# Shared PSUM bank used later, the last stage begun inside the one before, and another order in the first stage of an attention and feed-forward layer

**Profile.** How to read it: one execution, slowest core, us unless ns; L and a number is a source line. 1 busy time by engine, 2 the same in 40 slices (tenths; PEclk the granted TensorE clock), 3 DMA queues, 4 the chain that set the end, 5 groups by cost and what they waited for, 6 DMA issues and landing times.

```text
span 4109.6 us, 56715 instructions; the slowest of 8 cores (4084.3 to 4109.6 us)
## 1 busy us (share of the span) xinstructions
PE 3627.0 (88%) x17088; PEld 1631.9 (40%) x17088; DVE 1982.2 (48%) x3806; ACT 1218.5 (30%) x2178; POOL 178.6 (4%) x332
## 2 busy tenths in 40 slices
PE   1578888888886899999999999999995999999998
PEld 1233333333332344444444444444442444444444
DVE  4446556555655566666666666666660212011211
ACT  3345555555556222222222232222220000000000
POOL 0000000000000000000000000000000001000000
PEclk9799999999999999999999999999997999999999
DMA  5112122112211655555555555555548858995664
GB/s 155 39 24 39 29 37 45 32 30 39 39 31 33 121 116 124 124 128 134 134 134 116 124 116 122 126 131 134 134 108 279 279 207 278 270 291 209 241 220 149
DMA packets 209795, 526.07 MB, mean 128 GB/s; under 512 B 13408, under 2 KB 142432, under 8 KB 181344
## 3 DMA queue, kind: packets, MB, share of 16 engines
q0 software_dynamic: 45184, 167.79, 22.2%
q1 hardware_dynamic: 154816, 295.72, 21.9%
q10 hardware_dynamic: 9504, 58.92, 4.4%
HBM read 507.71 MB, written 148.90 MB: 160 GB/s over the span
## 4 chain that ended last, share of the span: by engine, by line
PE 70%; DVE 12%; issue 7%; DMA 7%; ACT 3%; DVEq 0%; ACTq 0%; SPq 0%; POOL 0%; POOLq 0%
PE ps_o L749 23%; PE ps_b L653 13%; PE ps_c L653 7%; PE ps_a L653 6%; PE bank_b L507 5%; PE bank_a L507 4%; DMA w_scr<-w2xy 4%; PE bank_c L507 3%; PE bank_o L626 3%; DVE us L1017 2%; PE bank_s L603 2%; DMA ust<-us_scr 2%; PE ps_h L676 1%; PE bank_t L584 1%; DVE hid L1014 1%
## 5 line engine op out<-in xcount | busy, mean ns | idle before, releaser
L749 PE MATMUL ps_o<-w2st,ust 128*128 128x512 f16 x4224 | 916.3, 380 | 41.4 <-DMA ust<-us_scr 41.4
L749 PEld LDWEIGHTS ps_o<-w2st,ust 128*128 128x128 bf16 x4224 | 414.0, 98 | 543.0 <-issue 47.2
L1154 ACT ACTIVATE attn<-bank_s,rk 128x512 bf16<-128x512 f32 (+3 forms) x640 | 396.8, 622 | 388.7 <-PE bank_s L603 246.1
L653 PE MATMUL ps_a<-x,wa 128*128 128x512 f16 x2048 | 486.6, 381 | 24.1 <-DMA wb<-w 24.1
L795 DVE SCALAR_TENSOR_TENSOR cacc<-ps_o,cacc 128x512 f32<-128x512 f32 x192 | 125.3, 687 | 690.4 <-PE ps_o L749 690.2
L927 DVE TENSOR_TENSOR zs<-zs,attn 128x512 bf16<-128x512 bf16 (+3 forms) x640 | 244.6, 382 | 143.2 <-ACT attn L1154 78.7
L653 PEld LDWEIGHTS ps_a<-x,wa 128*128 128x128 f16 x2048 | 198.3, 98 | 263.3 <-issue 31.2
L1290 ACT ACTIVATE w2xy<-ps_h 128x512 f16<-128x512 f32 x256 | 151.5, 599 | 314.5 <-PE ps_h L676 193.2
L653 PE MATMUL ps_b<-s2x,tw 128*128 128x512 f16 x1024 | 242.3, 379 | 0.0
L653 PE MATMUL ps_b<-x,wb 128*128 128x512 f16 x1024 | 242.0, 379 | 0.0
L653 PE MATMUL ps_c<-s1x,tw 128*128 128x512 f16 x1024 | 241.9, 379 | 0.0
(11 more groups left out here) (115 smaller groups left out, 4084.7 us busy)
## 6 DMA issues: line engine op xcount, KB each, us to landing
ust<-us_scr SPq DMA_DIRECT2D x112, 1024.0 KB, 12.2
us_scr<-us SPq DMA_DIRECT2D x64, 896.0 KB, 6.8
w2st<-w_scr ACTq DMA_DIRECT2D x56, 1024.0 KB, 11.2
w_scr<-w2t SPq DMA_DIRECT2D x64, 640.0 KB, 4.5
wa<-w POOLq DMA_DIRECT2D x64, 512.0 KB, 11.8
wb<-w POOLq DMA_DIRECT2D x64, 512.0 KB, 15.7
w2in<-w2p POOLq DMA_DIRECT2D x64, 512.0 KB, 6.5
ust<-so_scr SPq DMA_DIRECT2D x28, 1024.0 KB, 8.2
```

Of the source, the lines that this page charges most:

```text
L653: mm = e.matmul(bank[:], lhs[:, dc * 128:(dc + 1) * 128], xop(x, dc, c), start=(start and dc == 0), stop=(stop and dc == 7), skip_group_ch ...
L749: m = e.matmul(ps_o[tt][:], ust[wr][:, o:o + 128], rhs[:, j * 512:(j + 1) * 512], start=(kb == 0 and j == 0), stop=(kb == KB - 1 and j == 7))
L1154: e.activation(attn[g % 5][:, off:512], bank_s[g % 2][:, off:512], AF.Square, scale=rk[h % 2][:, j:j + 1]).then_inc(ac_g.h, ac_g.up(("sq", ...
```

**Timings so far.**

- time, median of 3 runs: 4107.45 us (4102.59 to 4747.91)
- time of the profiled execution: 4111.16 us
- its span, the slowest of 8 cores: 4109.6 us (cores 4084.3 to 4109.6)
- TensorE matmul busy: 3627.0 us (88%)
- VectorE busy: 1982.2 us (48%)
- ScalarE busy: 1218.5 us (30%)
- DMA: 526.07 MB, mean 128 GB/s
- mean granted TensorE clock, by core: 0.982 to 0.984

**Task.**

```python
def reference(x, Wq, Wk, Wv, Wo, gamma, beta, W1, W2, W3):     # x: 8 x 2048 x 2048, f32
    xn = layernorm(x)
    # linear attention, 16 heads of 128, causal
    q = layernorm_over_head((xn @ Wq.T) * gamma + beta) * 128 ** -0.5
    k = layernorm_over_head((xn @ Wk.T) * gamma + beta)
    v = xn @ Wv.T
    attn = where(causal, (q @ k.T) ** 2, 0)                    # per head
    o = (attn @ v) / (sum(attn, axis=-1) + 1e-5)
    # feed-forward, hidden size 8192
    hidden = fwht(silu(xn @ W1.T) * (xn @ W3.T))               # Walsh-Hadamard over 8192
    return x + o @ Wo.T + hidden @ W2.T
```

**Patch.** Shared bank: `plan_st` places each short matmul two slots (three for `y == 1`) after the end of its product instead of one, and within a slot it comes after `value` instead of before. First stage: two constants, and then x, are loaded by SyncE's queue, the other constants after the fifth tile of x; the first two units of attention weights wait for the x tiles 3 and 7; in each slot VectorE does the shift of the last tile before the statistics of the next, and ScalarE norms and copies the older tiles before it begins the next one's `rstd`. Gate and up to down: buffers are laid in another order, so that some of the down stage's lie over buffers that come free early; three blocks of activations, two of `W2` and two accumulators are loaded once the products that read what lay there are done, and three output tiles of the first block are computed between the last Hadamard matmuls. TensorE no longer waits for the whole stage, but bank by bank.

```diff
 def plan_st():
-    todo = sorted((ends[(s, P_OF_Y[y])] + 1, s, y) for s in range(NS) for y in range(4))
+    todo = sorted((ends[(s, P_OF_Y[y])] + (3 if y == 1 else 2), s, y) for s in range(NS) for y in range(4))
...
-    consts = ((identh, identh_d), (epsc, eps_d), (cmat, cmat_d), (gam, gamma_d), (bet, beta_d),
+    consts = ((epsc, eps_d), (identh, identh_d), (cmat, cmat_d), (gam, gamma_d), (bet, beta_d),
...
-    wfa = [[fsb(f"wa_{m}{i}", [128, 2048], F16) for i in range(2)] for m in range(2)]
-    wfb = [[fsb(f"wb_{m}{i}", [128, 2048], F16) for i in range(2)] for m in range(2)]
+    for i in range(2):
+        for m in range(2):
+            wfa[m][i] = fsb(f"wa_{m}{i}", [128, 2048], F16)
+        for m in range(2):
+            wfb[m][i] = fsb(f"wb_{m}{i}", [128, 2048], F16)
...
-    cacc = [bsb(f"cacc_{i}", [128, 8 * 512], F32) for i in range(4)]
-    ust = [bsb(f"ust_{i}", [128, 2 * 8 * 512], BF16) for i in range(NR)]
-    w2st = [bsb(f"w2st_{i}", [128, 8 * 512], F16) for i in range(NR)]
+    ust_alloc(1)
+    w2st_alloc(0)
+    w2st_alloc(1)
+    cacc_alloc(0)
+    ust_alloc(3)
+    cacc_alloc(3)
+    ust_alloc(2)
+    cacc_alloc(2)
+    ust_alloc(0)
+    w2st_alloc(2)
+    w2st_alloc(3)
+    cacc_alloc(1)
...
 def gpsimd_program(e):
             if u >= 2:
                 e.wait_ge(pe_g.h, pe_g.at(("P", 2 * u - 3, 3)))
+            else:
+                e.wait_ge(q_x[3].h, q_x[3].at(7 if u else 3))
...
+        e.wait_ge(pe_f.h, pe_f.at(("P7", 1, NU - 1, 1)))
+        load_acc(e, 0, 0)
+        e.wait_ge(pe_f.h, pe_f.at(("P5", 1, NU - 1, 1)))
+        load_acc(e, 0, 3)
         ffn_ended(e)
         load_wo(e, 0, 0, 0)
         load_wo(e, 0, 1, 1)
-        load_acc(e, 0, 0)
-        load_acc(e, 0, 3)
         load_acc(e, 0, 2)
...
 def sync_program(e):
+        for dst, src in consts[:2]:
+            e.dma_start(out=dst[:], in_=src).then_inc(q_c0.h, q_c0.up("c"))
         for pos in range(NTT):
+            if pos == 5:
+                for dst, src in consts[2:]:
+                    e.dma_start(out=dst[:], in_=src).then_inc(q_const.h, q_const.up("c"))
...
+                if k == 2 * NU - 1:
+                    e.wait_ge(pe_f.h, pe_f.at(("P1", 1, NU - 1, 1)))
+                    load_us_block(e, 1)
+                    e.wait_ge(pe_f.h, pe_f.at(("P6", 1, NU - 1, 1)))
+                    load_us_block(e, 2)
+                    e.wait_ge(pe_f.h, pe_f.at(("P2", 1, NU - 1, 1)))
+                    load_w2_block(e, 0)
+                    load_w2_block(e, 1)
                 if k > 0:
                     store_us(e, k - 1)
+                if k == 2 * NU - 2:
+                    e.wait_ge(pe_f.h, pe_f.at(("P3", 1, NU - 2, 1)))
+                    for i in range(2):
+                        e.wait_ge(q_us[i].h, q_us[i].at((NU - 3, i)))
+                    e.wait_ge(q_w2o.h, q_w2o.at(2 * NU - 4))
+                    load_us_block(e, 0)
         store_us(e, 2 * NU - 1)
         ffn_ended(e)
-        for w in range(14 * KB):
+        for w in range(3, 14 * KB):
             load_us_block(e, w)
...
 def tensor_program(e):
-        e.wait_ge(q_const.h, q_const.at("c"))
+        e.wait_ge(q_c0.h, q_c0.at("c"))
         tensor_attn(e)
         groups_ended(e)
         tensor_ffn(e)
-        ffn_ended(e)
         tensor_down(e)
...
 def tensor_attn(e):
             if 0 <= g < NSTEP:
                 score(g)
+            if 0 <= g - 3 < NSTEP:
+                value(g - 3)
             if t in ST:
                 shared(ST[t])
-            if 0 <= g - 3 < NSTEP:
-                value(g - 3)
             for s, p, d in GROUPS.get(t, ()):
                 products(s, p, d)
...
 def tensor_ffn(e):
+        for tt in range(2):
+            down_tile(e, 0, tt)
         had(2 * NU - 1, 2)
+        down_tile(e, 0, 2)
         had(2 * NU - 1, 3)
...
+    def bank_free(e, w, tt):
+        if w:
+            qb, n = divmod(w // KB - 1, 7)
+            e.wait_ge(dv_b.h, dv_b.at((qb, n, tt, len(PRODUCTS[n][1]) - 1)))
+            return
+        k = 2 * NU - 1
+        if tt == 0:
+            e.wait_ge(ac_f.h, ac_f.at(("silu", 0, k)))
+        elif tt == 1:
+            e.wait_ge(dv_f.h, dv_f.at(("hid", 0, k)))
+        elif tt < 6:
+            e.wait_ge(dv_f.h, dv_f.at(("c21" if tt < 4 else "c12", tt % 2, k)))
+        else:
+            e.wait_ge(dv_f.h, dv_f.at(("us6" if tt == 6 else "us7", k)))
...
+    def down_tile(e, w, tt):     # the waits and the 8 matmuls of the old loop, for one tile
...
+    def tensor_down(e):
+        for w in range(14 * KB):
             for tt in range(8):
+                if w or tt > 2:
+                    down_tile(e, w, tt)
...
 def vector_attn(e):
+            if 1 <= t <= NTT:
+                shift(t - 1)
             if t < NTT:
                 stats(t)
-            if 1 <= t <= NTT:
-                shift(t - 1)
...
-            if t == 6:
+            if t == 8:
                 w_sums_1(0)
                 w_sums_2(0)
...
 def scalar_program(e):
-        for dst, src in consts:
-            e.dma_start(out=dst[:], in_=src).then_inc(q_const.h, q_const.up("c"))
...
-        for w in range(14 * KB):
+        for w in range(2, 14 * KB):
             if w % KB < KB - 1:
                 load_w2_block(e, w)
...
 def scalar_attn(e):
-            if t < NTT:
-                norm(t)
             if 1 <= t <= NTT:
                 normed(t - 1)
             if 2 <= t < NTT + 2:
                 turned_x(t - 2)
+            if t < NTT:
+                norm(t)
```

More of the change, by code:

```diff
@@ L226, in build_pass @@
     fsb, fps = alloc(fc)
-    wfa = [[fsb(f"wa_{m}{i}", [128, 2048], F16) for i in range(2)] for m in range(2)]
-    wfb = [[fsb(f"wb_{m}{i}", [128, 2048], F16) for i in range(2)] for m in range(2)]
+    wfa, wfb = [[None, None], [None, None]], [[None, None], [None, None]]
+    for i in range(2):
[3 more added lines that the diff above has]
+            wfb[m][i] = fsb(f"wb_{m}{i}", [128, 2048], F16)
     tw1 = [fsb(f"tw1_{m}", [128, 1024], F16) for m in range(2)]
@@ L250, in build_pass, with ust_alloc, w2st_alloc, cacc_alloc @@
     bsb, bps = alloc(bc)
-    cacc = [bsb(f"cacc_{i}", [128, 8 * 512], F32) for i in range(4)]
-    ust = [bsb(f"ust_{i}", [128, 2 * 8 * 512], BF16) for i in range(NR)]
-    w2st = [bsb(f"w2st_{i}", [128, 8 * 512], F16) for i in range(NR)]
+    ust, w2st, cacc = [None] * NR, [None] * NR, [None] * 4
+    def ust_alloc(i):
+        ust[i] = bsb(f"ust_{i}", [128, 2 * 8 * 512], BF16)
+    def w2st_alloc(i):
+        w2st[i] = bsb(f"w2st_{i}", [128, 8 * 512], F16)
+    def cacc_alloc(i):
+        cacc[i] = bsb(f"cacc_{i}", [128, 8 * 512], F32)
+    ust_alloc(1)
[10 more added lines that the diff above has]
+    cacc_alloc(1)
     wor = [[bsb(f"wor_{kh}{n}", [128, 8 * 512], F16) for n in range(2)] for kh in range(2)]
@@ L259, in sem @@
         return Sem(ctx, nc, name, table, unit)
+    q_c0 = sem("q_c0", 16)
     q_const = sem("q_const", 16)
@@ L631, in tensor_attn @@
             g = t - A0
+            if t == NTT - 6:
+                e.wait_ge(q_const.h, q_const.at("c"))
             if 1 <= t <= NTT:
@@ L723, in tensor_ffn @@
                 had(k, 1)
+        for tt in range(2):
+            down_tile(e, 0, tt)
         had(2 * NU - 1, 2)
+        down_tile(e, 0, 2)
         had(2 * NU - 1, 3)
         pe_f.seen["last"] = pe_f.n
-    def tensor_down(e):
-        for w in range(14 * KB):
-            wr, kb = w % NR, w % KB
-            q, n = divmod(w // KB, 7)
+    def bank_free(e, w, tt):
[13 more added lines that the diff above has]
+    def down_tile(e, w, tt):
+        wr, kb = w % NR, w % KB
+        q, n = divmod(w // KB, 7)
+        c, tl = divmod(tt, 4)
+        rhs = w2st[wr]
+        if kb == KB - 1 and len(WO_SUMS[n]) == 1:
+            kh, nn = WO_SUMS[n][0]
+            rhs = wor[kh][nn]
+        if tt == 0:
             e.wait_ge(q_bu[wr].h, q_bu[wr].at(w))
-            rhs = w2st[wr]
             if kb < KB - 1:
@@ L736, in tensor_down @@
             elif len(WO_SUMS[n]) == 1:
-                kh, nn = WO_SUMS[n][0]
-                rhs = wor[kh][nn]
                 e.wait_ge(q_wor[kh][nn].h, q_wor[kh][nn].at(q))
@@ L741, in tensor_down @@
                 e.wait_ge(dv_b.h, dv_b.at(("wo", q, n)))
-            for tt in range(8):
[L743 to L756, removed]
+        if kb == 0:
+            bank_free(e, w, tt)
+        for j in range(8):
+            o = c * 4096 + j * 512 + tl * 128
+            m = e.matmul(ps_o[tt][:], ust[wr][:, o:o + 128], rhs[:, j * 512:(j + 1) * 512],
+                         start=(kb == 0 and j == 0), stop=(kb == KB - 1 and j == 7))
+        if kb == KB - 1:
+            m.then_inc(pe_b.h, pe_b.up(("tile", q, n, tt)))
+            if tt == 7:
+                pe_b.seen[("blk", w)] = pe_b.n
+        elif tt == 7:
+            m.then_inc(pe_b.h, pe_b.up(("blk", w)))
+    def tensor_down(e):
+        for w in range(14 * KB):
+            for tt in range(8):
+                if w or tt > 2:
```

(1 more changed line is left out.)

**Effect.** New time over old: 0.9406, so faster.

The changed kernel took 3861.2 us, median of four runs (3859.44 to 3863.92), against 4105.47 us before in the same comparison: a ratio of 0.9406, interval 0.9391 to 0.9421. Its profiled execution took 3859.44 us; the span shown is that of the slowest core, 3857.9 us, against 4109.6 us, 251.7 us less.

What follows compares the result with a forecast made beforehand. It took TensorE to be held by waits for fresh evictions in attention, for x's norm and copies first, for activations before down: 4107 - 125 - 20 - 35 - 40 + 5 = 3892 us; predicted 3890 us, range 3830 to 3970 us.

Steps and rivals of the forecast that it cites:

- the term for the shared bank: Attention: a slot more and standing behind the value matmul cover nearly all waits for fresh evictions, -125 us.
- the norm's order: First stage: with statistics last, TensorE's waits for ScalarE's copies of the transposed x shrink, -35 us.
- the start of the down stage: Start of down: activations, W2 blocks and accumulators arrive ahead, ending a 39.3 us standstill: -40 us, 5 us returned by later blocks.
- The prediction's picture: Attention: one slot more, about 2 us, covers nearly all shared-bank waits, none longer than 2.1 us.
- the three kinds of wait that it counted: Attention: TensorE's waits before small shared-bank matmuls for an operand just evicted, 77.7 + 40.0 + 27.6 = 145 us.
- The 10 us that were to come back as jitter of the other engines: Attention: about 10 us of the gain return as other engines' jitter in shorter slots.
- the feared late scores: Attention: late normalised q and k delay first scores some 8 us in 16 heads; part of the slower case, about 4150 us.
- The start of the first stage, 20 us: First normed tile: with two small constants and x ahead, TensorE's 41.1 us wait falls to about 20 us, -20 us.
- the chain loses 2 to 4 us in most of 16 slots: First stage: loss per slot from copies behind the next tile's norm and its statistics, basis of the -35 us.

**Why the prediction was right, and which terms were mis-sized.**

The prediction said 3890 us, range 3830 to 3970, for a kernel that took 3861.2 us; direction and places were right, and its sizes were off in both directions. That the sum came so near is in part luck: on the spans the term for the shared bank was 54 us too small, those for the norm's order and for the start of the down stage together 29 us too large.

**The main cause: the short matmuls into the shared bank come later.** In attention TensorE stood in front of these matmuls, waiting for an operand that VectorE or ScalarE had just begun to evict. With the slots and the order of the shared bank changed alone, the kernel took 3931.43 us against about 4110 us, and its span was 181.0 us shorter, of 251.7 us for the whole change. The later slots alone gave 157.6 us of span and 151.0 us in attention, the place behind the value matmul alone 32.9 us of span and 41.9 us in attention. The prediction's picture, that one slot of about 2 us covers waits of at most 2.1 us, held: the three kinds of wait that it counted fell from 145 to 2.4 us.

**The term for it, 125 us, was too small.** It measured 169.8 us in attention and 9.1 us just ahead of it. Two things were left out or undercounted. The prediction summed three kinds of wait, 145.3 us; all waits in front of the shared bank in attention summed to 197.1 us and fell to 46.7 us, by 150.4 us. And it took the idle time as the whole cost: each wait also lets the last matmul drain with nothing behind it, 0.38 us for one that otherwise takes 0.21 us. The same matmuls show 22.4 us less busy time after the change. The 10 us that were to come back as jitter of the other engines aren't seen as a loss of their own. Nor did the feared late scores come: TensorE's waits in front of the scores in attention were 5.9 us before and 5.9 us after.

**The start of the first stage, 20 us, was about right:** the first transpose began at 16.0 instead of 41.1 us. With the first weights issued at once it began at 21.05 us, so 5.0 us are the weights' share of the DMA engines. Of the other 20.1 us, 19.2 are the wait for ten constants, the last of which let VectorE begin at 32.74 us before and no longer held it in that run (13.53 us). The prediction had put the wait down to the shared DMA engines; most of it was the wait for constants that the first tile doesn't need.

**The norm's order, 35 us, was right in kind and too large.** From the first to the last transpose it measured 23.9 us. With the old order put back into the changed kernel that stretch took 136.5 instead of 108.6 us, so the order is worth 27.9 us there, and the other changes of the first stage took back 3.9 us (136.5 against 132.6 us before). The estimate that the chain loses 2 to 4 us in most of 16 slots was the mis-sized step: 27.9 us are 1.7 us a tile.

**The start of the down stage, 40 us less 5 us, is the step that failed:** it measured 17.1 us, and the down stage itself 0.4 us. The prediction took it that loads begun earlier would all have arrived. TensorE still stood for 25.8 us, from 2848.9 us on, and its granted clock fell to 0.50, the lower of its two levels. SyncE issued the loads of activations only from 2842.9 us and those of `W2` from 2847.6 us, and they had to share the DMA engines with the accumulators. Windows of the changed kernel show it:

```profile
2850.00:2860.00 10.00, 0.00 (x0) 0.00 (x0) 1.29 (x2) 0.10 (x1) 0.00 (x0) 0.69 1.02 335
2860.00:2870.00 10.00, 0.00 (x0) 0.00 (x0) 0.00 (x0) 0.00 (x0) 0.00 (x0) 0.50 0.99 340
2870.00:2880.00 10.00, 5.38 (x19) 2.15 (x20) 0.00 (x0) 0.00 (x0) 0.00 (x0) 0.62 0.85 295
```

The last three columns are the granted clock, the DMA share and GB/s. The share is 0.99 to 1.02 at 335 to 340 GB/s while TensorE does nothing: the stage's start is bound by what the DMA engines move. With the two early accumulator loads taken out of this stretch, the wait for `W2` fell to 13.1 us, but 12.8 us were then lost where the accumulators were needed, and nothing was won. The Trainium skill, "DMA: Bandwidth & Descriptors", section "Issuing engines are not separate DMA queues", states that transfers of all issuing engines run on the same 16 DMA engines and interleave; this pair of runs agrees, since without the loads issued by GpSimd a block issued by SyncE was waited for 13.5 us less on core 4 (26.6 to 13.1 us) and 12.0 us less on core 6 (25.5 to 13.5 us).

Gate and up, of which the prediction said nothing, was 6.3 us shorter on the slowest core, 4.0 us of it in waits for ScalarE's copies of the folded weights (8.8 to 4.8 us). That isn't shown to be the change's doing: on the eight cores of the kernel before, the stage took 1726.2 to 1738.7 us, and with the order within the slot alone, an edit outside this stage, it took 1748.6 us with 17.2 us of those waits.

**What to carry to other kernels.**

When an in-order engine stands in many short waits for operands that another engine has just begun to make, move the consumer one slot further before reordering within the slot: here the slot alone took 151.0 us from attention and the order alone 41.9 us. Sum every wait in front of the resource, not the three largest kinds, and add for each the drain that it exposes, here about 0.17 us. Judge an edit by the stage that it acts in, too: the span of the slowest core gave the order 32.9 us, since another stage of that core happened to be 9.9 us longer. Before counting on an early load, look at the DMA share of the stretch that it moves into: at a share of 1.0 it only changes which wait comes first.

**What the runs showed that was not expected.**

Busy time isn't the same for the same work: 4390 matmuls took 879.3 us and 4394 took 856.9 us at the same mean clock of 0.99. Fewer of them stood in front of a gap: TensorE's waits in attention went from 226 to 110, and 116 times 0.17 us is an estimate of 20 of the 22.4 us.

Ten small constants, eight of them not needed for the first tile, cost 19.2 us at the start: issued by ScalarE while x and weights were loaded too, they took up to 27 us to land, as the list of DMA issues of the kernel before shows (KB each, median us to landing):

```profile
xt<-x SPq DMA_DIRECT2D x4, 1024.0 KB, 15.9
...
epsc_s<-epsc ACTq DMA_DIRECT2D x1, 1.0 KB, 13.2
...
oneD_s<-oneD ACTq DMA_DIRECT2D x1, 0.2 KB, 26.8
```

Taking the early accumulators out to let a block of `W2` come sooner won nothing: the down stage's waits on core 4 were 26.6 us with them and 30.0 us without, on core 6 25.5 and 30.4 us.
